# A grouped-attention layer between wide ones: outputs summed before the output projection, and emptied from their bank one slot earlier

**Profile.** One profiled execution on the slowest core, in us unless ns is written; L12 is line 12 of the kernel. 1 busy time (PEld: TensorE's weight loads), 2 busy tenths in 40 slices (PEclk: granted clock), 3 DMA queues, 4 the chain that ended last, 5 costly groups with the idle time before them and its releaser, 6 DMA issues.

```text
span 754.0 us, 19274 instructions
## 1 busy us (share of the span) xinstructions
PE 717.7 (95%) x5805; PEld 569.8 (76%) x5805; DVE 555.3 (74%) x2563; ACT 619.1 (82%) x2572; POOL 354.7 (47%) x428
## 2 busy tenths in 40 slices
PE   6989999999999999999999999999999999899996
PEld 5777877778877777877777676778786877687774
DVE  6566676766766766676998888898979897667664
ACT  4987887877887877777998989998989898877774
POOL 5563543434654333434464757655454544333331
PEclk9999999999999999999999999999999999999999
DMA  7395665655676555535776788776677777745553
GB/s 219 106 271 168 186 189 174 188 160 180 217 226 208 179 162 162 168 127 175 218 242 195 236 263 248 216 231 215 205 230 220 214 219 229 211 156 169 169 168 126
DMA packets 182919, 147.88 MB, mean 196 GB/s; under 512 B 13632, under 2 KB 145824, under 8 KB 182816
## 3 DMA queue, kind: packets, MB, share of 16 engines
q1 hardware_dynamic: 182160, 146.59, 63.1%
q10 hardware_dynamic: 656, 0.06, 0.1%
HBM read 79.48 MB, written 67.11 MB: 194 GB/s over the span
## 4 chain that ended last, share of the span: by engine, by line
PE 69%; DVE 12%; ACT 7%; issue 7%; DMA 2%; SPq 1%; POOL 1%; ACTq 0%
PE ps_p L513 13%; PE ps_p L515 12%; PE ps_p L514 12%; PE ps_o L663 10%; PE ps_s L622 10%; ACT probs L833 5%; PE ps_y L513 4%; DVE probs L1007 3%; PE ps_y L514 2%; PE ps_y L515 2%; DVE ps_s L990 2%; DVE o_hl L1018 2%; PE ps_o L670 2%; PE ps_s L633 2%; DMA probsT<-blocks 1%
## 5 line engine op out<-in xcount | busy, mean ns | idle before, releaser
L833 ACT ACTIVATE probs<-ps_s,nmax 128x128 f32<-128x128 f32 x1024 | 367.9, 394 | 108.5 <-DVE nmax L990 94.4
L469 POOL TENSOR_TENSOR probs<-probs,rden 128x512 f32<-128x512 f32 x252 | 262.4, 1042 | 369.3 <-DVE rden L1001 367.8
L990 DVE CUSTOM_DVE_ANT_0 ps_s<-ps_s,bias 128x128 f32<-128x128 f32 x768 | 199.5, 322 | 112.5 <-issue 112.5
L833 ACT ACTIVATION_READ_ACCUMULATOR probs<-ps_s,nmax 128x1 f32 x1024 | 237.1, 234 | 0.0
L1007 DVE STREAM_TRANSPOSE probs<-probs 128x512 f32<-128x512 f32 x252 | 174.2, 691 | 1.4 <-POOL probs L469 1.4
L622 PEld LDWEIGHTS ps_s<-k_sb,q_sb 64*128 64x128 f32 x1536 | 93.3, 188 | 35.0 <-ACT probs L833 22.8
L663 PE MATMUL ps_o<-probsT,v_sb 128*64 128x128 f32 x1504 | 102.8, 279 | 13.8 <-issue 6.9
L622 PE MATMUL ps_s<-k_sb,q_sb 64*128 64x128 f32 x1536 | 111.6, 285 | 1.1 <-ACT probs L833 0.9
L990 DVE DVE_READ_ACCUMULATOR2_ANT nmax<- 128x1 f32 x768 | 108.2, 141 | 0.0
L663 PEld LDWEIGHTS ps_o<-probsT,v_sb 128*64 128x64 f32 x1504 | 80.7, 137 | 31.4 <-issue 18.0
L513 PE MATMUL ps_p<-c_hl,w_hl 128*128 128x512 f32 x192 | 78.6, 409 | 6.9 <-DVE nk L940 6.0
(11 more groups left out here) (123 smaller groups left out, 1143.8 us busy)
## 6 DMA issues: line engine op xcount, KB each, us to landing
blocks<-probs SPq DMA_DIRECT2D x252, 256.0 KB, 2.6
probsT<-blocks SPq DMA_DIRECT2D x504, 128.0 KB, 2.9
raw<-in_raws SPq DMA_DIRECT2D x29, 256.0 KB, 3.8
raw<-in_raws SPq DMA_DIRECT2D x24, 192.0 KB, 3.2
xT<-in_x SPq DMA_DIRECT2D x4, 256.0 KB, 4.4
out_x<-xT SPq DMA_DIRECT2D x4, 256.0 KB, 3.3
v_sb<-in_rows ACTq DMA_DIRECT2D x1, 49.5 KB, 3.2
tok_i<-in_tokens ACTq DMA_DIRECT2D x1, 1.5 KB, 2.9
```

The source lines that it names most:

```text
L469: pool.tensor_tensor(p, p, rden[:, n % 4, :].unsqueeze(1).unsqueeze(3).to_broadcast([P, NB32, 4, BL]), ALU.mult).then_inc(norm_done, 1)
L833: last = act.activation(dst, src, ACT.Exp, scale=scale, bias=nmax[:, n % 4, j:j + 1], accum_out=den[:, n % 4, j:j + 1])
L990: last = dve.tensor_tensor_reduce(sc, sc, bias[:, layer, :], 1.0, FAR, ALU.add, ALU.min, nmax[:, n % 4, j:j + 1])
```

**Timings so far.**

| what | value |
|---|---|
| median of 3 runs (lowest, highest) | 757.11 us (754.2, 762.03) |
| profiled execution: its own time, its span | 755.81 us, 754.0 us |
| granted TensorE clock, mean | 0.997 |
| busy share of the span: PE, DVE, ACT, POOL | 95%, 74%, 82%, 47% |
| wide stretch 50 to 250 us, busy: PE, DVE, ACT, POOL | 200.00, 132.75, 161.82, 88.31 of 200 us |
| mixed stretch 480 to 520 us, busy: PE, DVE, ACT, POOL | 38.36, 33.97, 36.85, 22.92 of 40 us |
| first and last projection of the grouped outputs start | 400.6 us, 676.6 us |

**Reference program.**

```python
# wide layer (0, 1, 3)
logits = q @ k.T * 64 ** -0.5 + col_bias          # 16 heads, head size 64
x = softmax(logits) @ v @ Wo + bo + x
# grouped layer (2): 4 key/value heads, 4 repeats r of each, head size 8
xn = x * rsqrt(mean(x * x) + eps) * norm_w
scores = einsum('btgrd,bsgd->bgrts', q(xn), k(ctx)) * 8 ** -0.5
out = einsum('bgrts,bsgd->btgrd', softmax(scores), v(ctx)).reshape(B, T, 128)
x = x + out @ wo
```

**Patch.** The values of the grouped layer are kept with 8 columns per head inside a strip of zeros (`nv`, 24 + 8 + 24 columns). The weighing of repeat p takes a window of 32 columns of it, shifted by 8p, so that its output stands in rows 32h + 8p and is zero elsewhere. VectorE adds the four outputs of a group in `no_sum` (a copy, then three additions), ScalarE casts the sum once, GpSimd makes the low part, and one projection of three matmuls is left. The value projection has 32 columns instead of 128. One weight tile of 128x512 fewer is loaded and split. Within the mixed stretch the outputs, wide and grouped ones, are taken out of their bank in the slot of the weighing (`TAKEN`), not in the one after. The grouped projection stands 3 slots behind its last weighing instead of 2, but for the last group.

```diff
+VPAD = P // KV - RD
-TLAG, OLAG, YLAG = 2, 7, 2
+TLAG, OLAG, YLAG, NYLAG = 2, 7, 2, 3
-        put(weigh_at("n", ng, REP - 1) + YLAG, "ny", ng)
+        put(weigh_at("n", ng, REP - 1) + (NYLAG if ng < NG - 1 else YLAG), "ny", ng)
-    items += [(20 + 4 * i, "n", i) for i in range(3)]
+    items += [(20 + 4 * i, "n", i) for i in range(2)]
+TAKEN = {}
+for _n in UNITS:
+    for _unit in UNITS[_n]:
+        TAKEN.setdefault(_n + (0 if AT["n", 0, REP - 1, 1] < _n < AT["n", NG - 1, 2, 0] else 1), []).append(_unit)
+NSUM = {weigh_at("n", ng, REP - 1) + 2: ng for ng in range(NG)}
-        nw_hl = sb("nw_hl", [P, 2, 12, P], F32R)
+        nw_hl = sb("nw_hl", [P, 2, 8, P], F32R)
-        nv = sb("nv", [P, NB, P])
-        no_hl = sb("no_hl", [P, REP, 2, NT], F32R)
+        nv = sb("nv", [P, NB, KV, 2 * VPAD + RD])
+        no_sum = sb("no_sum", [P, NT])
+        no_hl = sb("no_hl", [P, 2, NT], F32R)
...
+            def n_lower(ng):                                     # GpSimd
+                pool.wait_ge(no_hi, ng + 1)
+                pool.tensor_tensor(no_hl[:, 1, :], no_sum[:, :], no_hl[:, 0, :].bitcast(F32), ALU.subtract)\
+                    .then_inc(no_lo, 1)
...
+                if n in NSUM:
+                    n_lower(NSUM[n])
...
-                        mm = three(bank_of("nv", ng)[:, b * P:(b + 1) * P],
+                        of = slice(k * KV * RD, (k + 1) * KV * RD)
+                        mm = three(bank_of("nv", ng)[:, b * KV * RD:(b + 1) * KV * RD],
                                    (c_hl[:, 0, k, tok(ng * NB + b)], c_hl[:, 1, k, tok(ng * NB + b)]),
-                                   (nw_hl[:, 0, 6 + k, :], nw_hl[:, 1, 6 + k, :]), k == 0, k == KT - 1)
+                                   (nw_hl[:, 0, 6, of], nw_hl[:, 1, 6, of]), k == 0, k == KT - 1)
...
-                pe.wait_ge(o_lo, O_NTH["n", ng, REP - 1] + 1)
-                for r in range(REP):
-                    mm = three(bank_of("ny", ng)[:, 0:NT], (nw_hl[:, 0, 8 + r, :], nw_hl[:, 1, 8 + r, :]),
-                               (no_hl[:, r, 0, :], no_hl[:, r, 1, :]), r == 0, r == REP - 1)
-                mm.then_inc(made, 1)
+                pe.wait_ge(no_lo, ng + 1)
+                three(bank_of("ny", ng)[:, 0:NT], (nw_hl[:, 0, 7, :], nw_hl[:, 1, 7, :]),
+                      (no_hl[:, 0, :], no_hl[:, 1, :]), True, True).then_inc(made, 1)
...
-                                           nv[:, b, 32 * h:32 * h + 32], probsT[:, (first + b) % PTR, :, h, :],
+                                           nv[:, b, h, VPAD - RD * p:VPAD - RD * p + 32],
+                                           probsT[:, (first + b) % PTR, :, h, :],
...
+            def n_upper(ng):                                     # ScalarE
+                act.wait_ge(o_lo, O_NTH["n", ng, REP - 1] + 1)
+                if ng:
+                    wait_made(act, "ny", ng - 1)
+                act.activation(no_hl[:, 0, :], no_sum[:, :], ACT.Copy).then_inc(no_hi, 1)
...
             for n in range(FIRST - 5, LAST):                     # ScalarE
-                for unit in UNITS.get(n - 1, ()):
-                    o_upper(*unit)
+                for kind, s, p in TAKEN.get(n, ()):
+                    if kind == "w":
+                        o_upper(s, p)
+                if n in NSUM:
+                    n_upper(NSUM[n])
...
             def o_lower(kind, s, p):                             # VectorE
-                dve.wait_ge(o_hi, O_NTH[kind, s, p] + 1)
                 if kind == "w":
+                    dve.wait_ge(o_hi, WO_NTH[kind, s, p] + 1)
                     dve.tensor_tensor(o_hl[:, p % 2, 1, :], o_bank(kind, s, p)[:, :], o_hl[:, p % 2, 0, :].bitcast(F32),
                                       ALU.subtract).then_inc(o_lo, 1)
+                    return
+                dve.wait_ge(o_ready, O_NTH[kind, s, p] + 1)
+                o = o_bank(kind, s, p)[:, 0:NT]
+                if p == 0:
+                    wait(dve, no_lo, s)
+                    dve.tensor_copy(no_sum[:, :], o).then_inc(o_lo, 1)
                 else:
-                    dve.tensor_tensor(no_hl[:, p, 1, :], o_bank(kind, s, p)[:, 0:NT], no_hl[:, p, 0, :].bitcast(F32),
-                                      ALU.subtract).then_inc(o_lo, 1)
+                    dve.wait_ge(o_lo, O_NTH[kind, s, p - 1] + 1)
+                    dve.tensor_tensor(no_sum[:, :], o, no_sum[:, :], ALU.add).then_inc(o_lo, 1)
...
-                for unit in UNITS.get(n - 1, ()):                # VectorE
+                for unit in TAKEN.get(n, ()):
                     o_lower(*unit)
```

More of the change, by code:

```diff
@@ L186 @@
 Y_NTH = numbered(("y",))
-O_NTH = {}
+O_NTH, WO_NTH = {}, {}
 for _n in sorted(UNITS):
@@ L190 @@
         O_NTH[_unit] = len(O_NTH)
+        if _unit[0] == "w":
+            WO_NTH[_unit] = len(WO_NTH)
+TAKEN = {}
[3 more added lines that the diff above has]
+NSUM = {weigh_at("n", ng, REP - 1) + 2: ng for ng in range(NG)}
 def xs_slot(ws):
@@ L290, in build_program @@
         o_ready, o_hi, o_lo = sem("o_ready"), sem("o_hi"), sem("o_lo")
+        no_hi, no_lo = sem("no_hi"), sem("no_lo")
         made, nh_hi, used = sem("made"), sem("nh_hi"), [sem(f"used{i}") for i in range(PRING)]
@@ L454, in _ @@
             pool.memset(nk[:, :, :, :].bitcast(F32), 0.0).then_inc(cleared, 1)
+            pool.memset(nv[:, :, :, :], 0.0).then_inc(cleared, 1)
             def lower(j):
@@ L706, in _ @@
                         if of[0] == 0:
-                            for i in range(3):
+                            for i in range(2):
                                 wait_lower(pe, RAW_AT["n", i])
@@ L800, in nv_copy, with o_upper @@
                     act.wait_ge(o_ready, O_NTH["n", ng - 1, REP - 1] + 1)
[L801 to L809, removed]
-                else:
-                    if s:
-                        wait_made(act, "ny", s - 1)
-                    act.activation(no_hl[:, p, 0, :], o_bank(kind, s, p)[:, 0:NT], ACT.Copy).then_inc(o_hi, 1)
+                else:
+                    act.wait_ge(cleared, 2)
+                sign_used(act.activation(nv[:, :, :, VPAD:VPAD + RD], bank_of("nv", ng)[:, 0:NB * KV * RD]
+                                         .rearrange("p (b h d) -> p b h d", b=NB, h=KV), ACT.Copy), "nv", ng)
+            def o_upper(s, p):
+                act.wait_ge(o_ready, O_NTH["w", s, p] + 1)
+                if s or p > 1:
+                    act.wait_ge(y_ready, Y_NTH[("y", s, p - 2) if p > 1 else ("y", s - 1, p + 6)] + 1)
+                act.activation(o_hl[:, p % 2, 0, :], o_bank("w", s, p)[:, :], ACT.Copy).then_inc(o_hi, 1)
+            def n_upper(ng):
[3 more added lines that the diff above has]
+                act.activation(no_hl[:, 0, :], no_sum[:, :], ACT.Copy).then_inc(no_hi, 1)
             def t_copy(n):
@@ L1109 @@
     nwq = a["L2_xattn_wq"].reshape(C, KV, REP, RD)
-    nwo = a["L2_xattn_wo"].reshape(KV, REP, RD, C)
     ctx = a["ctx_2048"].reshape(B * T, KT, P).transpose(2, 1, 0)
@@ L1129 @@
                 raws[j, :, r * P:(r + 1) * P] = spread(nwq[:, :, r].reshape(C, KV * RD), 4)
-        elif of[0] == 1:
+        else:
             for k in range(KT):
@@ L1133 @@
                 raws[j, :, k * P:(k + 1) * P] = spread(a["L2_xattn_wk"][part], 4)
-                raws[j, :, (KT + k) * P:(KT + k + 1) * P] = spread(a["L2_xattn_wv"][part], 1)
-        else:
-            for r in range(REP):
-                raws[j, :, r * C:(r + 1) * C] = spread(nwo[:, r].reshape(KV * RD, C).T, 1).T
+                raws[j, :, KT * P + k * KV * RD:KT * P + (k + 1) * KV * RD] = a["L2_xattn_wv"][part]
+            raws[j, :, 3 * P:4 * P] = a["L2_xattn_wo"]
     arrays = {
```

**Predicted.** TensorE was taken as the nearest bound in the mixed stretch, ScalarE close behind. TensorE's 8.6 us plus 1 to 2 us of shorter gaps, ScalarE's saving running alongside, gave 757 - 10 = 747 us, range 739 to 757 us.

**Effect.** New time over old: 1.0064, so slower.

| | before | changed |
|---|---|---|
| median (lowest to highest, 12 runs each) | 757.38 us (754.2 to 762.03) | 762.28 us (760.28 to 767.22) |
| ratio, 95% interval | | 1.0064 [1.0045, 1.0083] |
| profiled execution: its own time, its span | 755.81, 754.0 us | 767.22, 765.3 us |
| mixed stretch 480 to 520 us, busy of 40: PE, DVE, ACT, POOL | 38.36, 33.97, 36.85, 22.92 | 36.77, 35.01, 36.16, 25.22 |

The changed kernel is 0.64% slower, where 10 us less had been forecast. The profiled execution is the slowest of its twelve, so the profile serves here for its mixed stretch, which ran at the full granted clock; the totals go by the medians.

What follows compares the result with a forecast made beforehand.

Steps and rivals of the forecast that it cites:

- Nine of twelve output projections off TensorE: TensorE, mixed stretch: nine matmuls per group removed, starting 0.12 us apart, over 8 groups, save 8.6 us.
- 1 to 2 us of shorter gaps: Mixed stretch: VectorE's waits for grouped scores, 25.3 us in 24 waits, shrink, giving 1 to 2 us.
- The shorter value projection: TensorE: 32 columns instead of 128 save nothing, since 128- and 256-column matmuls both start 0.11 us apart.
- Three casts per group off ScalarE: ScalarE: four casts per group become one, saving 9.5 us alongside TensorE's saving, not added to it.
- The earlier emptying: Mixed stretch, output bank emptied a slot earlier: 2 to 4 us back, the same lost to ScalarE's wait for the weighing.
- The way to the other side: ScalarE's 0.6 us copy and wait before exponentials delay about 32 wide scores: 19 us less 9 saved, 767 us.

**Why the prediction was wrong.**

The main cause: in the mixed stretch the wide outputs are cast by ScalarE in the slot of their weighing, so ScalarE waits for TensorE with its copies and exponentials behind it, and TensorE then waits for those, for the copies most. With the wide outputs alone taken one slot later the changed kernel took 750.03 us instead of 762.28, 12.3 us less; with wide and grouped ones taken later, 747.38 us, 14.9 us less. The early taking of both kinds, put into the kernel before as its only change, took that from 758.14 to 768.14 us, 10.0 us more (there ScalarE casts the grouped outputs early as well).

- **Nine of twelve output projections off TensorE, 8.6 us, with 1 to 2 us of shorter gaps behind them: right in sum.** With the sum but the late taking the kernel took 747.38 us, 10.8 us below the kernel before, ratio 0.9863 [0.9812, 0.9914]. VectorE's waits for grouped scores fell from 25.3 to 16.1 us between 360 and 620 us, and TensorE's idle time there from 13.6 to 9.4 us; that is more than 1 to 2 us, and no run measured the two terms apart.
- **The shorter value projection worth nothing: right, as far as its rows show.** With 32 columns its matmuls start 0.11 us apart, as with 128; with 256 the step is 0.11 to 0.12 us. The Trainium skill, in "TensorE: Matmul & The Clock Gate", section "LDWEIGHTS (loading the stationary operand)", makes the time to load weights depend on their columns alone; an estimate by its formula is 107 ns for the 128 columns of weights that each of these matmuls has. The steps agree with it, and the profile shows the loads themselves, of 0.19 us each, starting 0.11 us apart; no run changed the weights to try it.
- **Three casts per group off ScalarE, running beside TensorE's saving and not adding to it.** The 10.8 us is about what TensorE's terms alone forecast, which fits; no run took the casts away alone.
- **The earlier emptying set to nothing: wrong, and the step that failed.** The prediction gave it 2 to 4 us of saved waits for the output bank and took the same away for ScalarE's wait. The loss was mis-sized: in the kernel before, the early taking alone costs 10.0 us net, not 0. The saved wait is there, TensorE's stand ahead of the wide weighings in the kernel before from 360 to 620 us (us in total, times, longest us):

```profile
PE ps_o L663 <- issue: 6.2, 6, 1.5
```

  It goes with the early taking of the grouped outputs (with only the wide ones taken early, 4.3 us of it stand), but it brought no time: with only the grouped ones taken early TensorE stood 4.6 us for exponentials instead, and the kernel took 750.03 us beside 747.38 us with none. The early taking of the wide outputs brought ScalarE's wait for the weighing, 10.9 us in the changed kernel, and TensorE's wait for copies behind it, 8.9 us, neither of which is there when everything is taken late. TensorE's idle time between 360 and 620 us is 9.4 us with everything taken late, 11.2 us with only the grouped outputs early, 21.8 us with only the wide ones and 21.8 us with both.
- **The way to the other side named the right place, but not the price.** It was a cast of 0.6 us and a wait, put ahead of the exponentials at about 32 wide weighings, 19 us, ending at 767 us. By the kernel's slot table 26 wide outputs are taken early, not 32, and the 0.6 us are a cast that the kernel before makes too; the wait itself got no price. That 12.3 to 14.9 us and 762.28 us were measured, not far from it, is in part luck. The sentence left out the copies: the projections' banks wait behind the cast as well. A result over 1% slower had 0.09; the measured 0.64% slower falls to "within 1%", which had 0.31, and lies 5.3 us above the range. A row for a higher upper end was there: ScalarE was busy 36.9 of 40 us, so that a wait put in ahead of its queue had little slack to hide in.
- **The early taking of both kinds treated as one: too coarse.** Taking only the wide outputs early gave 762.0 us, only the grouped ones 750.03 us. VectorE takes a grouped output without ScalarE; that was in the diff.

The parts don't add: -10.8 and +10.0 us would make the kernel 0.8 us faster, and it is 4.9 us slower. On top of the early taking the sum is worth only 5.9 us (768.14 to 762.28). TensorE's idle time shows where the rest stays: between 360 and 620 us the sum lowers it from 13.6 to 9.4 us with the late taking, but with the early taking it is 20.1 us without the sum and 21.8 us with it. Why the sum closes no gaps once ScalarE is held up was not tried by a run of its own. Nor was VectorE's part of the early wide taking, which follows ScalarE's cast, moved back alone.

**What to carry to other kernels.**

A bank emptied sooner can be a wait moved, not removed: ask which in-order engine now waits for the producer, and what stands behind that wait in its queue. Here 6.2 us of TensorE's waits for a bank gave way to 16.8 us of waits for ScalarE, 8.9 us for its copies and 7.9 us for its exponentials, the exponentials in part by the early taking of the grouped outputs. When a change bundles a saving and a reordering, or a reordering of two kinds of work, price them apart; and do not count a wait as free on an engine that is busy 36.9 of 40 us, as ScalarE was here.

**What the runs showed of the hardware.**

A queue in order passed a stall on. In the changed kernel ScalarE stood idle from 520.12 to 521.22 us, waiting for a weighing, while a projection that had been finished at 518.14 us waited to be copied; the copy came behind the cast, at 522.02 us. When ScalarE's early cast was put behind its copies, TensorE's wait for these fell from 8.9 to 0.4 us, and VectorE's wait for the cast rose from 6.3 to 17.9 us. The Trainium skill, in "TensorE: Matmul & The Clock Gate", section "Architectural detail: the array is 16× 32×32, not 1× 128×128", calls the queues of ScalarE and VectorE strict first-in, first-out; for ScalarE the trace agrees, by the copy that waited from 518.14 to 522.02 us.

The granted clock explains much of the scatter between runs of one kernel, but not this result. Runs of the kernel before with a mean granted clock of 0.997 took 755.57 to 755.81 us, two with 0.988 took 760.31 and 761.99 us. Of the changed kernel the runs at 0.993 took 760.28 to 762.52 us; those of the kernel before at 0.993 took 757.01 to 758.55 us, so that the changed kernel is slower at the same clock too. In the profiled executions TensorE idles 3.0 us at the end of the mixed stretch in both kernels, where two weighings share one slot and one bank; behind it the changed kernel's clock is at the lower level (1.2 GHz), the other's is not. The stretch right behind, the changed kernel first, then the kernel before (start and end, length, busy us of PE, PEld, DVE, ACT, POOL with the number of instructions, granted clock, DMA share, GB/s):

```profile
660.00:662.00 2.00, 1.87 (x18) 1.42 (x19) 0.76 (x3) 0.00 (x0) 0.15 (x1) 0.50 0.05 12
```

```profile
656.00:658.00 2.00, 1.93 (x22) 1.55 (x23) 0.81 (x2) 0.74 (x2) 0.09 (x1) 1.00 0.00 0
```

In the changed kernel with ScalarE's copies put ahead of its early cast, the clock also fell inside the mixed stretch, behind a stretch in which TensorE was busy 2.62 of 4.00 us:

```profile
380.00:384.00 4.00, 2.62 (x15) 1.73 (x13) 2.88 (x8) 3.33 (x14) 1.10 (x2) 1.00 0.71 219
384.00:388.00 4.00, 4.00 (x36) 3.23 (x37) 2.51 (x13) 2.46 (x13) 1.59 (x2) 0.58 0.59 183
```

What made it fall there and not in the changed kernel was not tried. That kernel's runs had mean clocks of 0.980 to 0.990; the one at 0.990 took 755.83 us, those at 0.980 763.18 and 763.48 us.
